# One chain of statistics for two norms in a six-block decoder on one core

## The chip, the cores and the metric

The kernel runs on one core of one Trainium2 chip. The metric is the device time of the whole program in microseconds (us), one launch, lower is better. Engines by their short names: PE is TensorE (matrix products and transposes), DVE VectorE, ACT ScalarE, POOL GpSimd, SP the queue that starts most DMAs.

## The reference

Six post-norm blocks follow each other on x of shape 4 x 256 x 256 (batch, positions, features): windowed attention, cross attention, experts, grouped attention, attention over a latent context of 1601 positions, and a last block that holds an attention and a mixture of experts. Only the join of the fifth and the sixth block matters here. The fifth ends in a layer norm; the sixth begins with an RMS norm (root mean square) of that layer norm's output:

```python
def _L1_xattn_ref(hidden_q, kv_c, Wq, w_kc_q, w_kc_kv, W_qr, W_kr, Wo):
    ...
    scores = jnp.einsum('bhsr,bhlr->bhsl', q_r, k_r)
    attn = jax.nn.softmax(scores, axis=-1)
    ctx_c = jnp.einsum('bhsl,bld->bhsd', attn, kv_r)
    ctx_lat = jnp.einsum('bhsd,hkd->bhsk', ctx_c, w_kc_kv)
    ctx = ctx_lat.transpose(0, 2, 1, 3).reshape(Bv, Sv, H * K)
    return ctx @ Wo.T

def _L1_ffn_ref(x, Wq, Wk, Wv, Wo, w_ln1, w_ln2, Wr, Wg, Wu, Wd):
    ...
    def _rmsnorm(x, w, eps=EPS):
        return x * jax.lax.rsqrt(jnp.mean(x * x, axis=-1, keepdims=True) + eps) * w
    ...
    xn = _rmsnorm(x, w_ln1)
    q = (xn @ Wq.T).reshape(b, s, NUM_HEADS, HEAD_DIM)
    ...
    x = residual + h @ Wo.T
    residual = x
    xn = _rmsnorm(x, w_ln2)
    moe_out = _moe(xn.reshape(-1, hid), Wr, Wg, Wu, Wd).reshape(b, s, hid)
    return residual + moe_out
...
x = _layernorm(x + _L1_xattn_ref(x, ctx_512, L1_xattn_Wq, L1_xattn_w_kc_q, L1_xattn_w_kc_kv, L1_xattn_W_qr, L1_xattn_W_kr, L1_xattn_Wo), axis=-1)
x = _layernorm(x + _L1_ffn_ref(x, L1_ffn_Wq, L1_ffn_Wk, L1_ffn_Wv, L1_ffn_Wo, L1_ffn_w_ln1, L1_ffn_w_ln2, L1_ffn_Wr, L1_ffn_Wg, L1_ffn_Wu, L1_ffn_Wd), axis=-1)

```

## The kernel before

x stays in SBUF as tile `X` (128 partitions, two tiles of 128 rows for each of the four batches b). Products want it transposed and split in two rounded halves, `XT_hi` and `XT_lo`. To hand a batch to the next block the kernel does the norm on DVE, transposes the normed rows on PE into a PSUM bank, lets ACT round the bank into `XT_hi` and lets DVE take the remainder into `XT_lo`.

**The names of the norm.** `row_stats` (L129 on) makes mean and variance of a batch's two row tiles (L132, L136). `first_guess` (L142, L145) and `newton` (L123, L125, L127) find one over the square root with integer and float steps on two columns of a small tile; three Newton rounds are needed. Each step waits for the one before it through a semaphore, `link`. `norm_vector` is the layer norm in four parts (part 0: statistics and guess, parts 1 to 3: a Newton round, and after the last the two passes that write the normed rows to `X`, L163). `rms_vector` is the RMS norm in the same four parts, with statistics of its own over the rows just normed, writing to `normed` (L183). Into the last block `enter_vector(b, part)` runs both one after the other, parts 0 to 7. `enter_scalar` keeps a copy of `X` in `x_in` on ACT (L249), `enter_tensor` transposes `normed` on PE (L193), `scaled_scalar` and `scaled_lower` write `XT_hi` (L227) and `XT_lo` (L233) with the norm's weight in.

**The latent block (name e).** 16 heads by 4 batches give N = 64 units. The loop index i runs to N + 2 as a software pipeline of eight steps per i: unit i gets its scores and exponentials, unit i-1 has its probabilities turned by PE (`turn`), rounded by ACT (`upper_pt`, L2504), taken the remainder of by DVE (`lower_pt`, L2571, "the probabilities' remainders"), and multiplied with the context by PE (`attend`). Unit i-2 ends its context (`lower_context`, L2576) and is projected out (`project_out`), and `add(i-3)` adds it to `X` (L2589). Every engine runs its own list in the order written; there is no scheduler. PE's `turn` of group g waits for the remainder of group g-2 (two banks, `tb_bank`), `attend` of a group waits for that group's remainder. The bank `aux` is shared by projections and the transposes of the entering norm. At i = 63 DVE runs `enter_vector(0, step)` after each step's other duties begin, at i = 64 `enter_vector(1, step)`.

**The last block's attention (name f)** begins when all 64 units are added. `narrow_attention` runs i from FIRST = -2 to LAST over 16 units: DVE takes row maxima (`maxima`, L1326 to L1329), adds their negatives to the queries (`lower_queries`, L1336), ACT takes one exponential over three banks per unit (L1250), PE makes scores, values and, beside them, the projections q, k and v of the coming batch. There the batches 2 and 3 enter: `enters(i)` says which parts of `enter_vector` DVE runs at step i, `enter_turns(i)` when PE transposes.

The lines that set the order at the end of e, on DVE:

```python
if i in (N - 1, N):
    b = i - N + 1
    if step == 0:
        dve.wait_ge(*x_added.at(N - BATCH + b + 1))
        if b == 1:
            scaled_lower(16 + b, b - 1, aux, 0)
    enter_vector(b, step)
```

## Time and profile before

| what | us |
|---|---|
| median of 3 runs | 1964.81 (1956.97 to 1965.35) |
| the profiled execution, its own time | 1970.6 |
| span of its trace | 1969.4 |
| PE busy in the span | 1807.6 (92%) |
| DVE busy in the span | 1312.9 (67%) |
| ACT busy in the span | 1080.3 (55%) |

The profiled execution took 1.2 us more than its span and 5.8 us more than the median. The page sorts the span into 40 slices; the stretch of this change lies in slices 33 to 35, from about 1620 to 1700 us after the span's start. A row of the timeline gives start, duration, engine, line, operation, output and inputs with their shapes, and in brackets how long the engine had sat idle and who released it. Two durations in a row can overlap by up to 0.1 us, since an engine may start an instruction before the one ahead has drained; so costs below are differences of starts where the rows allow it.

### The profile page before, as it was taken

Reading aid. Unit: us, or ns where it says so; the run is one execution under the profiler, and the core shown is the slowest. Engines: PE = TensorE matmul, PEld = TensorE weight load, DVE = VectorE, ACT = ScalarE, POOL = GpSimd, SP = SyncE. Lnnn points to the kernel's source line nnn. Section 1 sums busy time; section 2 is a strip of 40 time slices with the busy share of each in tenths; the row PEclk is TensorE's granted clock in tenths of the full one; section 3 lists DMA queues with packets and bytes.
Section 4 is the critical chain, followed back from the end, with each engine's and each line's share of the span. In section 5 each row is a group of like instructions: output and inputs, shape, how many; then the busy total and the mean of one; then the engine's idle time right before and its main releaser. Section 6 shows DMA issues by size and latency. Waiting matters only on the chain.

```text
span 1969.4 us, 41981 instructions
## 1 busy us (share of the span) xinstructions
PE 1807.6 (92%) x15695; PEld 1504.4 (76%) x15695; DVE 1312.9 (67%) x3373; ACT 1080.3 (55%) x2729; POOL 682.0 (35%) x671
## 2 busy tenths in 40 slices
PE   7999989869998899699999999999999997887995
PEld 6988976646656677599999999999999985764663
DVE  5677656742227666478888888888888887874223
ACT  4765663312213433378888888888888873431221
POOL 4643321232224522344433444443344430213221
PEclk8999999979999999899999999999999999996998
DMA  4000009322229000000000000000000002302223
GB/s 161 23 1 1 1 8 367 96 91 40 46 54 269 2 2 2 21 12 12 12 12 11 28 12 12 12 11 12 12 12 1 1 1 105 164 2 79 44 46 65
DMA packets 51861, 91.69 MB, mean 47 GB/s; under 512 B 4592, under 2 KB 43632, under 8 KB 49232
## 3 DMA queue, kind: packets, MB, share of 16 engines
q1 hardware_dynamic: 42928, 78.16, 11.9%
q0 software_dynamic: 8160, 10.29, 3.4%
q8 instruction: 130, 2.13, 0.4%
q10 hardware_dynamic: 576, 0.56, 0.1%
q14 instruction: 67, 0.55, 0.1%
HBM read 56.13 MB, written 32.87 MB: 45 GB/s over the span
## 4 chain that ended last, share of the span: by engine, by line
PE 77%; DVE 10%; ACT 5%; issue 3%; POOL 2%; DMA 2%; SPq 0%; ACTq 0%; DVEq 0%; POOLq 0%
PE bank L100 63%; PE bank L2399 9%; ACT d_PT L1250 2%; ACT landing L1250 1%; PE bank L1757 1%; PE bank L1082 1%; PE bank L447 1%; POOL c_rows L1637 1%; DVE tiny L125 1%; POOL g_rows L1637 1%; DVE a_t L647 1%; DVE e_PT_lo L2571 1%; PE bank L1736 1%; DVE tiny L127 1%; DVE X L163 1%
## 5 line engine op out<-in xcount | busy, mean ns | idle before, releaser
L2552 DVE TENSOR_REDUCE e_st<-bank 128x1 f32<-128x496 f32 (+2 forms) x512 | 292.0, 571 | 124.2 <-PE bank L100 123.2
L2489 ACT ACTIVATE e_P<-bank,e_st 128x496 f32<-128x496 f32 (+2 forms) x512 | 307.5, 601 | 96.3 <-DVE e_st L2556 94.0
L2571 DVE TENSOR_TENSOR e_PT_lo<-bank,e_PT_hi 128x512 fp32r<-128x512 f32 (+1 forms) x448 | 287.7, 642 | 0.0
L2399 PE MATMUL bank<-ident,e_P 128*128 128x128 f32 (+1 forms) x1664 | 259.9, 276 | 10.1 <-DVE e_PT_lo L2571 7.1
L2504 ACT CAST e_PT_hi<-bank 128x512 fp32r<-128x512 f32 (+1 forms) x448 | 248.5, 555 | 13.1 <-PE bank L2399 9.0
L100 PE MATMUL bank<-e_PT_hi,e_kv 128*128 128x256 f32 (+1 forms) x832 | 249.1, 320 | 0.0
L2399 PEld LDWEIGHTS bank<-ident,e_P 128*128 128x128 f32 (+1 forms) x1664 | 196.3, 141 | 36.6 <-issue 27.6
L100 PE MATMUL bank<-e_PT_lo,e_kv 128*128 128x256 f32 (+1 forms) x832 | 215.9, 280 | 0.0
L100 PE MATMUL bank<-e_KT,e_qk_hi 128*128 128x496 f32 (+2 forms) x512 | 200.1, 391 | 7.4 <-ACT e_P L2489 5.8
L100 PE MATMUL bank<-e_KT,e_qk_lo 128*128 128x496 f32 (+2 forms) x512 | 177.4, 347 | 0.0
L100 PEld LDWEIGHTS bank<-e_PT_lo,e_kv 128*128 128x128 f32 (+1 forms) x832 | 158.5, 191 | 2.4
L100 PEld LDWEIGHTS bank<-e_PT_hi,e_kv 128*128 128x128 f32 (+1 forms) x832 | 157.7, 190 | 2.6
L100 PE MATMUL bank<-mask_b,ident_b 128*128 128x128 bf16 (+1 forms) x871 | 122.8, 268 | 11.3 <-DVE d_nm L1329 6.9
L100 PEld LDWEIGHTS bank<-e_KT,e_qk_hi 128*128 128x128 f32 x512 | 96.4, 188 | 30.7 <-ACT e_P L2489 20.8
L2251 POOL TENSOR_TENSOR e_r<-x_in,e_ropeq 96x512 f32<-96x512 f32 x32 | 41.2, 1287 | 218.3 <-ACT x_in L2172 218.3
L2251 POOL TENSOR_TENSOR x_in<-x_in,e_ropeq 96x512 f32<-96x512 f32 x32 | 40.9, 1278 | 207.3 <-ACT x_in L2172 207.3
L100 PEld LDWEIGHTS bank<-mask_b,ident_b 128*128 128x128 bf16 x871 | 67.2, 100 | 47.9 <-issue 8.2
L2489 ACT ACTIVATION_READ_ACCUMULATOR e_P<-bank,e_st 128x1 f32 x512 | 102.6, 200 | 0.0
L1423 POOL TENSOR_SCALAR_AFFINE_SELECT landing<-landing 128x768 f32<-128x768 f32 x64 | 39.5, 642 | 169.7 <-ACT landing L1250 169.7
L100 PEld LDWEIGHTS bank<-e_KT,e_qk_lo 128*128 128x128 f32 x512 | 97.3, 190 | 0.1
L1250 ACT ACTIVATE d_PT<-bank 128x1536 f32<-128x1536 f32 x32 | 46.5, 1452 | 92.2 <-PE bank L100 92.2
L1250 ACT ACTIVATE landing<-bank 128x1536 f32<-128x1536 f32 x32 | 46.4, 1451 | 85.2 <-PE bank L100 85.2
(448 smaller groups left out, 5018.5 us busy)
## 6 DMA issues: line engine op xcount, KB each, us to landing
c_wall<-in_c_w SPq DMA_DIRECT2D x8, 1536.0 KB, 18.9
g_wall<-in_g_w SPq DMA_DIRECT2D x8, 1536.0 KB, 18.6
c_rows<-normed SPq DMA_DIRECT2D x9, 1040.0 KB, 12.8
g_rows<-normed SPq DMA_DIRECT2D x9, 1040.0 KB, 13.2
e_stage<-in_e_w SPq DMA_DIRECT2D x16, 416.0 KB, 3.2
c_xs<-c_rows SPq DMA_DIRECT2D x23, 130.0 KB, 2.1
g_xs<-g_rows SPq DMA_DIRECT2D x23, 130.0 KB, 2.1
landing<-in_a_wo SPq DMA_DIRECT2D x2, 1024.0 KB, 6.2
```

The lines of the kernel that those rows point to most:

```text
L100: return pe.matmul(o, a, b, start=start, stop=stop, skip_group_check=True)
L125: dve.tensor_tensor(s, s, v, ALU.mult).then_inc(link.sem, 1)
L127: dve.scalar_tensor_tensor(y, s, 1.5, y, ALU.add, ALU.mult).then_inc(link.sem, 1)
L1250: act.activation(PT[n % 2].rearrange("p a j n -> p (a j n)"), psum[:, B_BANK:B_BANK + 3, :].rearrange("p a n -> p (a n)"), ACT.Exp, scale= ...
L1423: last = pool.affine_select(blocks, blocks, pattern=pattern, compare_op=ALU.is_ge, fill=0.0, base=0, channel_multiplier=-1)
L1637: pool.indirect_dma_start(scratch[self.name][0][:, :], bass.IndirectOffsetOnAxis(ap=self.slots[:, n, k:k + 1], axis=0), self.payload[:, n, ...
L2251: pool.tensor_tensor(x1, v, self.ropeq[:, 0:2, :], ALU.mult)
L2399: last = pe.transpose(o[0:rows, c * SEQ + i * P:c * SEQ + (i + 1) * P], p[:, i, k0:k0 + rows], ident[:])
L2489: act.activation(Pm[u % 2][:, i, STARTS[j]:STARTS[j] + n], bank[score_bank[j]][:, 0:n], ACT.Exp, bias=s[:, i, 4:5], accum_out=s[:, i, j:j ...
L2504: act.copy(PT[at % PT_BUFS][0][0:rows, 0:n, :], bank[tb_bank[at % 2]][0:rows, 0:n * SEQ].rearrange("p (c n) -> p c n", c=n)).then_inc(*pt_ ...
L2552: last = dve.tensor_reduce(s[:, i, j:j + 1], bank[score_bank[j]][:, 0:PIECES[j]], AX.X, ALU.max)
L2571: dve.tensor_tensor(lo, bank[tb_bank[at % 2]][0:rows, 0:n * SEQ].rearrange("p (c n) -> p c n", c=n), hi.bitcast(F32), ALU.subtract).then_i ...
```

## The change

`enter_vector` no longer calls the two norms. It takes one set of statistics and makes both roots of them. With variance v and EPS = e, the layer norm's root is over v + e. The layer-normed row has mean 0 and mean square v / (v + e), so the RMS norm's root is over v / (v + e) + e; a reciprocal, a product and an addition on two columns make that second value beside the first. Guess and Newton rounds then run on four columns. The parts are five: 0 (statistics, both values, guess), 1, 2, 3 (a round each, the last followed by the passes to `X`), 4 (the passes to `normed`).

At the end of e, batch 0's parts run at i = 63 behind `lower_pt` of steps 3 to 7, not ahead of it from step 0. Its transposes go to a bank of the scores, idle by then, at step 2 of i = 64; ACT's copy of `X` is at step 1 and its rounding at step 2 of i = 64. Batch 1's part 0 runs behind the last `lower_pt` of i = 64, parts 1 and 2 at i = 65, and parts 3 and 4, its copy, transposes and halves move into FIRST of the block f. In f, batch 2's five parts are spread two, two, one over i = -1, 0, 1, and batch 3's one, two, one, one over i = 2 to 5. ACT keeps the first q, k, v products ahead of the entering copy there.

```diff
@@ -236,13 +236,37 @@
...
         def enter_vector(b, part):
-            if part < 4:
-                norm_vector(b, tiny[b], part)
-            else:
-                if part == 4:
-                    dve.wait_ge(x_normed, 16 + b + 1)
-                rms_vector(b, tiny[BATCH + b], part - 4, normed[b])
+            T = tiny[b]
+            var = T[:, 12:16].rearrange("p (t s) -> p t s", s=2)[:, :, 1]
+            v, y, s = T[:, 16:20], T[:, 20:24], T[:, 24:28]
+            if part == 0:
+                row_stats(b, T)
+                dve.wait_ge(link.sem, link.value)
+                dve.tensor_scalar(v[:, 0:2], var, EPS, None, ALU.add).then_inc(link.sem, 1)
+                dve.wait_ge(link.sem, link.step())
+                dve.reciprocal(s[:, 0:2], v[:, 0:2]).then_inc(link.sem, 1)
+                dve.wait_ge(link.sem, link.step())
+                dve.tensor_tensor(s[:, 2:4], s[:, 0:2], var, ALU.mult).then_inc(link.sem, 1)
+                dve.wait_ge(link.sem, link.step())
+                dve.tensor_scalar(v[:, 2:4], s[:, 2:4], EPS, None, ALU.add).then_inc(link.sem, 1)
+                link.step()
+                first_guess(v, y, s)
+            elif part < 4:
+                newton(v, y, s)
+            if part == 3:
+                dve.wait_ge(link.sem, link.value)
+                for i in range(2):
+                    normed_ = dve.tensor_scalar(X[:, 2 * b + i, :], X[:, 2 * b + i, :], T[:, 12 + 2 * i:13 + 2 * i],
+                                                y[:, i:i + 1], ALU.subtract, ALU.mult)
+                normed_.then_inc(x_normed, 1)
+            elif part == 4:
+                dve.wait_ge(x_normed, 16 + b + 1)
+                for i in range(2):
+                    scaled = dve.tensor_scalar(normed[b][:, i, :], X[:, 2 * b + i, :], y[:, 2 + i:3 + i], None, ALU.mult)
+                scaled.then_inc(xt_source, 1)
@@ -945,16 +969,20 @@
...
-                    if carried:
+                    if not entering:
                         return [(carried[i], k) for k in range(4)] if 0 <= i < len(carried) else []
+                    if i == FIRST:
+                        return [(entering[0], p) for p in (3, 4)]
                     if i < 2:
-                        return [(2, p) for p in range(3 * (i + 1), min(8, 3 * (i + 1) + 3))] if i > FIRST else []
-                    return [(3, 2 * (i - 2) + k) for k in range(2)] if i < 6 else []
+                        return [(2, p) for p in range(2 * (i + 1), min(5, 2 * (i + 1) + 2))]
+                    return [(3, p) for p in ((0,), (1, 2), (3,), (4,))[i - 2]] if i < 6 else []
...
-                    if carried:
+                    if not entering:
                         return [(carried[i - 1], TURN_BANK)] if 1 <= i <= len(carried) else []
+                    if i == FIRST:
+                        return [(entering[0], TURN_BANK)]
                     return [(2, TURN_BANK)] if i == 2 else [(3, TURN_BANK)] if i == 6 else []
@@ -1174,6 +1202,8 @@
...
                         if i == FIRST:
+                            if entering:
+                                enter_tensor(*enter_turns(FIRST)[0])
                             warm(9, B_BANK + 2)
@@ -1280,6 +1310,9 @@
...
                             routing.squash(0)
+                        if i == FIRST:
+                            for x in beside(i):
+                                side(*x)
                         if entering:
@@ -1291,7 +1324,7 @@
...
                             ahead.upper_kv(ahead.KEPT_BESIDE[i])
-                        for x in beside(i):
+                        for x in beside(i) if i > FIRST else []:
                             side(*x)
@@ -1386,6 +1419,9 @@
...
                         if i == FIRST:
+                            if entering:
+                                for b, part in enters(i):
+                                    enter_vector(b, part)
                             for x in beside(i):
@@ -1401,7 +1437,7 @@
...
                             side(*x)
-                        for b, part in enters(i):
+                        for b, part in enters(i) if i > FIRST else []:
                             if entering:
@@ -2291,6 +2327,8 @@
...
+            enter_bank = score_bank[0]
             KTb, kvb, w2, qr = latent.KTb, latent.kvb, latent.w2, latent.qr
@@ -2428,11 +2466,6 @@
...
-                    def norm_turn(b):
-                        aux_bank()
-                        enter_tensor(b, aux)
-                        free[0] = (xt_lo, 16 + b + 1)
@@ -2443,10 +2476,10 @@
...
                             half, j = divmod(step, 4)
-                            if step == 0 and i in (N, N + 1):
-                                norm_turn(i - N)
                             if v is not None and step < GROUPS:
                                 turn(v, step)
+                            if step == 2 and i == N:
+                                enter_tensor(0, enter_bank)
                             if step < LAG and w is not None and step - LAG + 8 < GROUPS:
@@ -2513,8 +2546,6 @@
...
                             half, j = divmod(step, 4)
-                            if step == 0 and i in (N, N + 1):
-                                scaled_scalar(16 + i - N + 1, i - N, aux, 0)
                             if u is not None:
@@ -2523,8 +2554,8 @@
...
                                 latent.keep_q(i + 2, bank[aux])
-                            if step == 4 and i in (N - 1, N):
-                                enter_scalar(i - N + 1)
+                            if step == 1 and i == N:
+                                enter_scalar(0)
                             if step == 6 and h < H and quarter < 3:
@@ -2536,6 +2567,8 @@
...
                                 norm_scalar(12 + BATCH, BATCH - 1, aux)
+                            if step == 2 and i == N:
+                                scaled_scalar(16 + 1, 0, enter_bank, 0)
                             if step == 7 and i + 2 < N:
@@ -2608,17 +2641,8 @@
...
                                 lower_qk(after)
-                            if step == 0 and i >= 3:
+                            if step == 0 and 3 <= i <= N + 1:
                                 add(i - 3)
-                            if i in (N - 1, N):
-                                b = i - N + 1
-                                if step == 0:
-                                    dve.wait_ge(*x_added.at(N - BATCH + b + 1))
-                                    if b == 1:
-                                        scaled_lower(16 + b, b - 1, aux, 0)
-                                enter_vector(b, step)
-                            elif i == N + 1 and step == 0:
-                                scaled_lower(16 + 2, 1, aux, 0)
                             if step == 6 and h < H and quarter < 3:
@@ -2631,6 +2655,18 @@
...
                                 norm_lower(12 + BATCH, BATCH - 1, aux)
+                            if i == N - 1 and step >= 3:
+                                if step == 3:
+                                    dve.wait_ge(*x_added.at(N - BATCH + 1))
+                                enter_vector(0, step - 3)
+                            if i == N and step == 3:
+                                scaled_lower(16 + 1, 0, enter_bank, 0)
+                            if i == N and step == 7:
+                                dve.wait_ge(*x_added.at(N - BATCH + 2))
+                                enter_vector(1, 0)
+                            if i == N + 1 and step in (2, 3):
+                                enter_vector(1, step - 1)
+                    add(N - 1)
@@ -2668,7 +2704,7 @@
...
             routing = Routing(scope, "g", 6, rows32, None)
-            after_f = narrow_attention("f", 5, 16, 16, 16, 0, after_e, "g", carried=(), entering=(2, 3),
+            after_f = narrow_attention("f", 5, 16, 16, 16, 0, after_e, "g", entering=(1, 2, 3),
                                        middle=True, wall=("g_w", wall, wall_in), routing=routing, spare=(11, 0))
```

The order of the instructions, without their waits, at three places. First DVE at i = 63, step 6, to i = 64 (`e_PT*_lo` are the probabilities' remainders, `tiny4` the RMS norm's small tile of batch 0, `tiny0` and `tiny1` those of the layer norms of batches 0 and 1). Before:

```order
L123 SCALAR_TENSOR_TENSOR tiny4<-tiny4 128x2
L125 TENSOR_TENSOR tiny4<-tiny4 128x2
L127 SCALAR_TENSOR_TENSOR tiny4<-tiny4 128x2
L183 TENSOR_SCALAR normed<-X,tiny4 128x256 x2
L2589 SCALAR_TENSOR_TENSOR X<-bank,e_st1,X 128x256 x2
L233 SCALAR_TENSOR_TENSOR XT_lo<-bank,ln_w,XT_hi 128x256 x2
L132 BN_STATS tiny1<-X 128x6 x2
L136 BN_AGGR tiny1<-tiny1 128x2 x2
L155 TENSOR_SCALAR tiny1<-tiny1 128x2
L142 TENSOR_SCALAR tiny1<-tiny1 128x2
L145 TENSOR_SCALAR tiny1<-tiny1 128x2
L2571 TENSOR_TENSOR e_PT1_lo<-bank,e_PT1_hi 128x512
```

And after:

```order
L123 SCALAR_TENSOR_TENSOR tiny0<-tiny0 128x4
L125 TENSOR_TENSOR tiny0<-tiny0 128x4
L127 SCALAR_TENSOR_TENSOR tiny0<-tiny0 128x4
L262 TENSOR_SCALAR X<-X,tiny0 128x256 x2
L268 TENSOR_SCALAR normed<-X,tiny0 128x256 x2
L2622 SCALAR_TENSOR_TENSOR X<-bank,e_st1,X 128x256 x2
L2604 TENSOR_TENSOR e_PT1_lo<-bank,e_PT1_hi 128x512
L2604 TENSOR_TENSOR e_PT2_lo<-bank,e_PT2_hi 128x512
L2609 TENSOR_TENSOR e_cx0_lo<-bank,e_cx0_hi 128x256
L2604 TENSOR_TENSOR e_PT3_lo<-bank,e_PT3_hi 128x512
L2604 TENSOR_TENSOR e_PT0_lo<-bank,e_PT0_hi 128x512
L233 SCALAR_TENSOR_TENSOR XT_lo<-bank,ln_w,XT_hi 128x256 x2
```

The remainders `e_PT1_lo` to `e_PT0_lo` of unit 63 now stand right behind the addition of unit 61; the wait for `XT_hi` at L233 moved behind four of them, and no statistics of batch 1 stand among them.

Second, DVE over the border of e and f, from the addition of unit 62 or 63 (`X<-bank,e_st*`) to f's first queries and maxima. Before:

```order
L2589 SCALAR_TENSOR_TENSOR X<-bank,e_st2,X 128x256 x2
L233 SCALAR_TENSOR_TENSOR XT_lo<-bank,ln_w,XT_hi 128x256 x2
L2576 TENSOR_TENSOR e_cx1_lo<-bank,e_cx1_hi 128x256
L2589 SCALAR_TENSOR_TENSOR X<-bank,e_st3,X 128x256 x2
L1305 TENSOR_TENSOR f_wq_lo<-landing,f_wq_hi 128x512
L1305 TENSOR_TENSOR f_wk_lo<-landing,f_wk_hi 128x512
L1305 TENSOR_TENSOR f_wv_lo<-landing,f_wv_hi 128x512
L1315 TENSOR_SCALAR f_q0<-bank,lanes 128x2x256 x2
L1326 TENSOR_REDUCE f_nm0<-bank 128x3
```

And after:

```order
L2622 SCALAR_TENSOR_TENSOR X<-bank,e_st3,X 128x256 x2
L1338 TENSOR_TENSOR f_wq_lo<-landing,f_wq_hi 128x512
L1338 TENSOR_TENSOR f_wk_lo<-landing,f_wk_hi 128x512
L1338 TENSOR_TENSOR f_wv_lo<-landing,f_wv_hi 128x512
L123 SCALAR_TENSOR_TENSOR tiny1<-tiny1 128x4
L125 TENSOR_TENSOR tiny1<-tiny1 128x4
L127 SCALAR_TENSOR_TENSOR tiny1<-tiny1 128x4
L262 TENSOR_SCALAR X<-X,tiny1 128x256 x2
L268 TENSOR_SCALAR normed<-X,tiny1 128x256 x2
L1348 TENSOR_SCALAR f_q0<-bank,lanes 128x2x256 x2
L1359 TENSOR_REDUCE f_nm0<-bank 128x3
```

Six instructions that end batch 1's norms (a Newton round, two double passes) now stand between f's weight remainders and its first queries `f_q0`.

Third, ACT in f at i = -1 to 1 (`landing<-bank` of 1536 columns is a unit's exponential, `f_k1` and `f_V1` the kept keys and values of batch 1). Before:

```order
L1250 ACTIVATE landing<-bank 128x1536
L249 COPY x_in<-X 128x512
L1231 ACTIVATE f_k1<-bank,lanes 128x2x256 x2
L1250 ACTIVATE landing<-bank 128x1536
L1506 CAST g_gate_hi<-landing 128x16
L1242 COPY f_V1<-bank 128x16x16 x2
```

And after:

```order
L1250 ACTIVATE f_q1<-bank,lanes 128x2x256 x2
L1280 ACTIVATE landing<-bank 128x1536
L1261 ACTIVATE f_k1<-bank,lanes 128x2x256 x2
L1280 ACTIVATE landing<-bank 128x1536
L1542 CAST g_gate_hi<-landing 128x16
L273 COPY x_in<-X 128x512
L1272 COPY f_V1<-bank 128x16x16 x2
L1280 ACTIVATE landing<-bank 128x1536
L227 ACTIVATE XT_hi<-bank,ln_w 128x256 x2
```

The copy `x_in<-X` of batch 2, which waits for the normed rows, moved from ahead of `f_k1` and the second exponential to behind them.

## Rows read from the trace of the kernel before

**Rows 1.** The page: span, busy time of PE, shares of the chain by engine

```profile
span 1969.4 us, 41981 instructions
...
PE 1807.6 (92%) x15695; PEld 1504.4 (76%) x15695; DVE 1312.9 (67%) x3373; ACT 1080.3 (55%) x2729; POOL 682.0 (35%) x671
...
PE 77%; DVE 10%; ACT 5%; issue 3%; POOL 2%; DMA 2%; SPq 0%; ACTq 0%; DVEq 0%; POOLq 0%
```

**Rows 2.** Windows: stretch, length, busy us (count) of PE, PEld, DVE, ACT, POOL; PEclk, DMA share, GB/s

```profile
1620.00:1640.00 20.00, 12.30 (x90) 10.21 (x88) 17.28 (x65) 11.31 (x30) 0.00 (x0) 1.00 0.01 1
1655.00:1660.00 5.00, 4.72 (x20) 3.13 (x21) 2.50 (x6) 1.66 (x3) 2.10 (x2) 0.66 0.15 51
1660.00:1680.00 20.00, 18.78 (x240) 15.50 (x242) 12.37 (x37) 5.23 (x8) 2.53 (x7) 1.00 0.91 371
1680.00:1700.00 20.00, 15.41 (x293) 12.22 (x286) 16.62 (x54) 8.61 (x13) 4.50 (x10) 1.00 0.65 272
1780.00:1800.00 20.00, 9.07 (x59) 7.51 (x60) 12.82 (x79) 2.73 (x6) 11.69 (x12) 0.50 0.39 134
```

**Rows 3.** Timeline of DVE, end of block e: start, duration, engine, line, operation, idle before

```profile
1620.69 0.88 DVE L2589 SCALAR_TENSOR_TENSOR X<-bank,e_st,X 128x256 f32<-128x256 f32 x2
...
1630.67 0.73 DVE L132 BATCH_NORM_STATS2 tiny<-X 128x6 f32<-128x256 f32 x2
...
1632.39 0.68 DVE L2571 TENSOR_TENSOR e_PT_lo<-bank,e_PT_hi 128x512 fp32r<-128x512 f32 x1
1632.99 0.15 DVE L123 SCALAR_TENSOR_TENSOR tiny<-tiny 128x2 f32<-128x2 f32 x1
...
1633.45 0.69 DVE L2571 TENSOR_TENSOR e_PT_lo<-bank,e_PT_hi 128x512 fp32r<-128x512 f32 x1
...
1634.84 0.15 DVE L123 SCALAR_TENSOR_TENSOR tiny<-tiny 128x2 f32<-128x2 f32 x1
...
1635.42 0.62 DVE L183 TENSOR_SCALAR normed<-X,tiny 128x256 f32<-128x256 f32 x2
1635.95 0.87 DVE L2589 SCALAR_TENSOR_TENSOR X<-bank,e_st,X 128x256 f32<-128x256 f32 x2
1638.57 0.88 DVE L233 SCALAR_TENSOR_TENSOR XT_lo<-bank,ln_w,XT_hi 128x256 fp32r<-128x256 f32 x2 [1.75 <-ACT XT_hi L227]
...
1644.66 0.74 DVE L163 TENSOR_SCALAR X<-X,tiny 128x256 f32<-128x256 f32 x2
...
1654.01 0.88 DVE L233 SCALAR_TENSOR_TENSOR XT_lo<-bank,ln_w,XT_hi 128x256 fp32r<-128x256 f32 x2 [1.68 <-ACT XT_hi L227]
...
1656.96 0.88 DVE L2589 SCALAR_TENSOR_TENSOR X<-bank,e_st,X 128x256 f32<-128x256 f32 x2 [1.74 <-PE bank L100]
```

**Rows 4.** Timeline of DVE, first units of block f

```profile
1661.29 1.41 DVE L1315 TENSOR_SCALAR f_q<-bank,lanes 128x512 f32<-128x512 f32 x2 [0.80 <-PE bank L100]
...
1670.99 0.56 DVE L1326 TENSOR_REDUCE f_nm<-bank 128x3 f32<-128x384 f32 x1 [2.59 <-PE bank L100]
...
1678.11 0.24 DVE L123 SCALAR_TENSOR_TENSOR tiny<-tiny 128x2 f32<-128x2 f32 x1
...
1681.89 0.55 DVE L1326 TENSOR_REDUCE f_nm<-bank 128x3 f32<-128x384 f32 x1
...
1693.59 0.74 DVE L132 BATCH_NORM_STATS2 tiny<-X 128x6 f32<-128x256 f32 x2
...
1696.52 0.55 DVE L1326 TENSOR_REDUCE f_nm<-bank 128x3 f32<-128x384 f32 x1
```

**Rows 5.** Timeline of ACT, block f, i = 0 and 1

```profile
1679.56 0.62 ACT L249 COPY x_in<-X 128x512 f32<-128x512 f32 x1 [2.51 <-DVE X L163]
...
1681.42 1.45 ACT L1250 ACTIVATE landing<-bank 128x1536 f32<-128x1536 f32 x1
```

**Rows 6.** Timeline of PE, block f: first scores and the maxima's turn of unit 2

```profile
1664.46 1.95 PE L100 MATMUL bank<-f_k,f_q 32*128 32x128 f32 x24
...
1683.01 0.41 PE L1082 MATMUL bank<-ident,f_nm 128*128 128x128 f32 x2 [1.10 <-ACT landing L1250]
```

## The prediction

> **What bounds the kernel now.** I read the page first, for the whole: PE is busy 1807.6 of 1969.4 us and holds 77% of the chain that ended last [rows 1]. An edit to DVE's small instructions can then pay only where DVE, not PE, sets the pace, so the second view is the windows over the stretch that the change touches. From 1620 to 1640 PE is busy 12.30 of 20 us and DVE 17.28; from 1680 to 1700 PE 15.41 and DVE 16.62; from 1660 to 1680 PE 18.78 [rows 2]. The end of the latent block is DVE's, the last block's first units are mixed.
>
> The third view is DVE's timeline from 1620.69, where it adds unit 60, to 1656.96, where it begins to add unit 63. Everything of block f waits for that last addition. Between these two starts lie 36.3 us. DVE has only three long waits there: 1.75 and 1.68 us for ACT's `XT_hi` ahead of the two L233, and 1.74 us for PE's last projection, 5.2 in all [rows 3]. The other 31.1 us are DVE's own list. What leaves the list should leave the time, unless the engines it feeds are right behind it. Ahead of each wait for `XT_hi` stands an addition, then PE's transposes and ACT's pass: a round trip over three engines with nothing queued on DVE beside it.
>
> **Part 1: one chain for two roots, end of e.** Removed, for each of two batches: the RMS norm's statistics and guess, from 1630.67 to 1632.39, 1.72 us; two Newton rounds of 0.46 (1632.99 to 1633.45) and one that is waited for, 0.58 (1634.84 to 1635.42) [rows 3]. That is 3.22 a batch, 6.44 for both. Added: a reciprocal, a product, an addition on two columns. The last Newton round is three dependent steps in 0.58, so 0.19 a step; three for each batch are 0.58, 1.16 for both. Four columns in place of two I cost at nothing: the duration of such a step is the start of an instruction, not its columns; its bounds are 0 and 0.01, since a whole pass of 256 columns in L183 takes 0.31, half of 0.62, and two columns of it are less than 0.01. The trace shows no reciprocal of two columns in these rows; bounds are the 0.15 of L123 and the 0.88 that a pair of L233 takes, and I take 0.19, since it reads two columns and not 512. Net: 5.28 us less.
>
> [...]
>
> **Part 2: what moves out of e.** Batch 1's last Newton round (0.58), its passes to `X` (0.74) and to `normed` (0.53, from 1635.42 to 1635.95 for batch 0) and one L233 (0.88) go to block f: 2.73 us [rows 3]. Parts 1 and 2 together take 8.0 us off DVE's list.
>
> **Part 3: the waits at the end of e.** The two waits for `XT_hi`, 3.43 us, go: batch 0's L233 now has four remainders ahead of it, 2.4 us at 0.60 each, and batch 1's is in f. What comes instead I walked through, each engine's list in its new order, with the durations of its rows and 0.04 to 0.15 us from one engine to the next. At i = 63 steps 0 to 3 DVE has no chain to fill its time and waits for PE's scores, about 1.0 in three pieces. At i = 64 the remainders wait for ACT's rounding, about 1.3 behind the transposes that moved between them, and 0.6 for the last group. The last projection still needs the last remainder's product, ACT's rounding and DVE's context remainder; batch 1's part 0 and two rounds stand in that gap as cover, and 0.9 of the old 1.74 stay. That makes 3.8 us of waiting in place of 5.2, 1.4 less. The bounds: as much waiting as before (0 gained), and none (5.2 gained). I stand near the lower one, because PE and ACT work in a ring with DVE there. End of e: 8.0 + 1.4 = 9.4 us less.
>
> ACT's copy of batch 0 moves from step 4 of i = 63 to step 1 of i = 64. It ran 0.6 us ahead of roundings that DVE was not yet ready for, so I cost both places at nothing; if DVE should wait for the roundings behind it, 0.6.
>
> **Part 4: the entry of f.** Batch 1's round and passes now stand ahead of the first queries. In the coordinates of before, DVE is free at 1660.49 (1661.29 less the 0.80 it waited) [rows 4]. The moved work, 0.58 + 0.74 + 0.53, ends at 1662.3, so L1315 starts 1.1 later. Who waits for it: PE's scores, which began at 1664.46 [rows 6], behind PE's own k and v products. The first half of 1.41 us is done at 1663.1, 1.3 us early. PE is the cover; without it 1.1 to 1.9 us are lost. L233 of batch 1 falls into the 2.59 us that DVE waits ahead of 1670.99 [rows 4]. PE's four transposes go between scores and filler products; they cost 0.4 on PE, half of it hidden by the wait for the maxima, 0.2 lost.
>
> **Part 5: f, i = -1 to 5.** At i = 0 DVE's chain ran from 1678.11 to the maxima of 1681.89, 3.8 us [rows 4]. Two rounds and the passes to `X` remain, 1.9. What follows is not DVE but ACT: it copied `x_in` at 1679.56 after 2.51 us of waiting for the normed rows, kept k and began the exponential at 1681.42 [rows 5]. With the copy behind the exponential, it starts when PE's scores are there. PE waited 1.10 for that exponential at 1683.01 [rows 6], so the gain is between 0 and 1.1; I take 1.0. At i = 2 batch 3's chain held the maxima from 1693.59 to 1696.52, 2.93 [rows 4]; part 0 alone is 1.72 + 2 x 0.19 = 2.1, so 0.8 less. Bounds 0 and 0.8. Later steps have room on DVE. Block f: 1.0 + 0.8 - 0.2 = 1.6 less.
>
> **Sum.** 9.4 + 1.6 = 11.0 us less, 0.56%. Against the profiled execution that is 1970.6 - 11.0 = 1959.6. That execution stood 5.8 above the median, so against the median 1964.8 - 11.0 = **1953.8 us**.
>
> **Rivals.** *The ring takes it back* (22%). PE turns a group, ACT rounds it, DVE takes the remainder, and PE may turn the next but one only then. For it: the new waits of part 3 are all in this ring, and DVE's 1632.39, 1633.45 are 1.06 apart while PE, ACT and the steps between them need about as long for a group. Against it: DVE waited 5.2 of 36.3 us before, none of it for a rounding of the probabilities. Price: 1.5 us more waiting than before and half of block f's gain, 8.0 - 1.5 + 0.8 = 7.3, 1957.5 us.
>
> *The entry of f is not covered* (8%). If the first scores wait for the queries, part 4 pays the whole 1.9 of moved work: 11.0 - 1.9 = 9.1, 1955.7 us.
>
> *More than forecast* (7%). If the i = 64 remainders follow each other without waiting, 1.9 us of part 3's waits go too: 12.9, 1951.9 us.
>
> *PE's clock falls and stays low* (3%), the one that ends slower. [...] Before, it was back at 1.00 from 1660 on. PE waits in more and other places after the change. If it stayed at the low level through 1660 to 1700, the 18.78 + 15.41 us of PE work there would double, 4.6 + 1.2 us of it into PE's idle time: 28 us more, 17 net, 1982 us. It decides from 11 us of PE work at the low level on. Against: there are eleven filler products ahead of block f, and f's PE work is dense. [...]
>
> **How the numbers follow.** The forecast has 60%. Its own range is 1951 to 1956. The range that should hold 8 in 10 takes in the ring's 1957.5, the uncovered entry and the waiting bounds of part 3, and the runs of before lie 8.4 us apart with a median of three: 1947 to 1960. A measurement of this kernel can tell about 0.5% from no change, here 9.8 us. The forecast clears that by 1.2 us only, so I give five sixths of its 60% and the 7% of "more" to faster: 0.57. The slower rival has 0.03, and 0.40 remains for no measurable change.
>
> **What would show it.** In the profile after: from the addition of unit 60 to that of unit 63 about 27 us in place of 36.3 (right within 26 to 28.5; the ring rival gives 30); no DVE wait for `XT_hi` in e; DVE waiting for PE's scores between the first remainders of unit 62; the first scores of f 7.5 us after the last addition of e starts (1656.96 to 1664.46), as before; the exponential of unit 1 about 1 us closer to the scores. The time would be wrong if another stretch, behind 1700, moved by more than 1 us, or if PE's clock differed over tens of microseconds.

## The result and the profile after

| | before | changed |
|---|---|---|
| median of 5 runs beside each other, us | 1964.81 | 1954.64 |
| lowest to highest, us | 1956.97 to 1965.93 | 1952.98 to 1956.66 |
| profiled execution, us | 1970.6 | 1954.62 |
| its span, us | 1969.4 | 1953.4 |

The ratio is 0.9951, with a 95% interval of 0.9933 to 0.9968: 0.5% faster. A second set of runs of the two kernels, with 28 runs of the kernel before and 7 of the changed one, gave 0.9950 (0.9926 to 0.9974). The forecast was 1953.8 us. A slip in the text ahead of it: seven of DVE's instructions (a round of three, two passes to `X`, two to `normed`) now stand between block f's weight remainders and its first queries, not six.

The page of the changed kernel answers to [rows 1]. PE is still the engine that is busy nearly all the time; DVE lost 56 instructions and 10 us of busy time.

```profile
span 1953.4 us, 41922 instructions
...
PE 1800.3 (92%) x15695; PEld 1498.6 (77%) x15695; DVE 1302.8 (67%) x3317; ACT 1080.6 (55%) x2729; POOL 682.1 (35%) x671
...
PE 77%; DVE 11%; ACT 5%; issue 3%; DMA 2%; POOL 2%; another core or an unknown queue 0%; SPq 0%; ACTq 0%; DVEq 0%; POOLq 0%
```

DVE's timeline at the end of block e in the changed kernel answers to [rows 3]. Columns: start, duration, engine, line, operation, and in brackets the idle time ahead of it with its releaser. L2622 is the addition of a unit (60, 61, 62 and 63 here), L2604 a remainder of the probabilities, L2609 the context's.

```profile
1617.65 0.88 DVE L2622 SCALAR_TENSOR_TENSOR X<-bank,e_st,X 128x256 f32<-128x256 f32 x2
1619.04 0.48 DVE L2585 TENSOR_REDUCE e_st<-bank 128x1 f32<-128x304 f32 x1 [0.51 <-PE bank L100]
...
1624.37 0.74 DVE L132 BATCH_NORM_STATS2 tiny<-X 128x6 f32<-128x256 f32 x2
...
1625.63 0.17 DVE L250 RECIPROCAL tiny<-tiny 128x2 f32<-128x2 f32 x1
1625.83 0.16 DVE L252 TENSOR_TENSOR tiny<-tiny 128x2 f32<-128x2 f32 x1
...
1631.36 0.87 DVE L2622 SCALAR_TENSOR_TENSOR X<-bank,e_st,X 128x256 f32<-128x256 f32 x2
...
1634.25 0.69 DVE L2604 TENSOR_TENSOR e_PT_lo<-bank,e_PT_hi 128x512 fp32r<-128x512 f32 x1 [0.50 <-ACT e_PT_hi L2537]
1635.48 0.69 DVE L2604 TENSOR_TENSOR e_PT_lo<-bank,e_PT_hi 128x512 fp32r<-128x512 f32 x1 [0.53 <-ACT e_PT_hi L2537]
1636.09 0.87 DVE L233 SCALAR_TENSOR_TENSOR XT_lo<-bank,ln_w,XT_hi 128x256 fp32r<-128x256 f32 x2
...
1638.79 0.42 DVE L2604 TENSOR_TENSOR e_PT_lo<-bank,e_PT_hi 65x256 fp32r<-65x256 f32 x1 [0.39 <-ACT e_PT_hi L2537]
1639.13 0.74 DVE L132 BATCH_NORM_STATS2 tiny<-X 128x6 f32<-128x256 f32 x2
...
1641.45 0.87 DVE L2622 SCALAR_TENSOR_TENSOR X<-bank,e_st,X 128x256 f32<-128x256 f32 x2
1642.24 0.41 DVE L2609 TENSOR_TENSOR e_cx_lo<-bank,e_cx_hi 128x256 fp32r<-128x256 f32 x1
...
1643.81 0.88 DVE L2622 SCALAR_TENSOR_TENSOR X<-bank,e_st,X 128x256 f32<-128x256 f32 x2
```

From the first of these rows to the last are 26.2 us, where [rows 3] have 36.3. The two waits for `XT_hi` and the wait for the last projection are gone. L233 follows a remainder without a gap. What is left are five waits, 2.2 us together.

**Marks, not spans.** The two profiled spans differ by 16.0 us, 6 more than the medians. The same instruction can be found in both traces, and the difference of its two starts can be followed through the program. 3.0 us of the 16.0 have come up by the addition of unit 60, in code that is the same in both. Between two executions of the changed kernel itself that place lies 4.9 us apart (1617.65 and 1622.59), and the difference comes in a few steps. The largest, 2.4 us, is between 765 and 794 us of the two. Here are windows from that stretch, first of the changed kernel, then of its second execution (run after_again below). Columns: stretch, length, busy us (and count) of PE, its weight loads, DVE, ACT, POOL, then the granted clock of PE, DMA share and GB/s.

```profile
780.00:790.00 10.00, 6.85 (x111) 4.63 (x104) 5.41 (x17) 3.86 (x4) 2.60 (x4) 1.00 0.01 2
```

```profile
783.00:793.00 10.00, 8.24 (x80) 5.42 (x72) 3.75 (x10) 2.34 (x4) 2.59 (x4) 0.69 0.00 0
```

The granted clock was 1.00 there in one execution and 0.69 in the other. The kernel before scatters in the same way: its 28 runs lie between 1957.3 and 1971.6 us, those under 1959 with a mean granted clock of 0.966 to 0.969 over the whole program, those from 1971.0 up with 0.958 to 0.962. So everything below is measured between marks: e is from the addition of unit 60 to that of unit 63, "entry" from there to the maxima of f's unit 0, and M1 to M6 from the maxima of unit 1 to those of unit 6.

| kernel, us | e | entry | M0 to M1 | M1 to M6 | all four |
|---|---|---|---|---|---|
| before | 36.27 | 9.49 | 4.54 | 30.16 | 80.46 |
| changed | 26.16 | 10.26 | 4.62 | 29.27 | 70.31 |
| changed, second execution | 26.51 | 9.27 | 4.62 | 29.27 | 69.67 |
| one_chain_old_places | 34.53 | 9.26 | 4.54 | 31.80 | 80.13 |
| two_chains_new_places | 29.52 | 11.74 | 6.30 | 27.71 | 75.27 |
| old_spread_in_f | 26.17 | 10.25 | 4.62 | 31.19 | 72.23 |
| list_plus_63 | 29.36 | 9.58 | 4.62 | 29.29 | 72.85 |
| list_plus_64 | 27.57 | 9.75 | 4.62 | 29.28 | 71.22 |
| passes_back_in_e | 27.99 | 9.26 | 4.62 | 29.27 | 71.14 |
| no_selection_unit_3 | 26.60 | 9.28 | 4.62 | 29.02 | 69.52 |
| tight_end | 25.87 | 9.27 | 4.62 | 29.30 | 69.06 |
| filled_gap | 26.19 | 9.26 | 4.62 | 29.28 | 69.35 |
| batch_3_later | 26.33 | 9.28 | 4.61 | 27.71 | 67.93 |
| three_together | 25.82 | 9.28 | 4.62 | 27.71 | 67.43 |

By the marks the change is worth 10.2 to 10.8 us. The entry's 9.3 or 10.3 us is the granted clock again: with the same work and the same 2.0 us wait of PE ahead of its last projection, the clock falls behind it in one execution, to 0.52 and 0.63, and stays at 1.00 in the other. The windows of the changed kernel from that wait on, then those of its second execution:

```profile
1641.80:1643.80 2.00, 1.09 (x8) 0.96 (x9) 1.74 (x9) 0.00 (x0) 0.00 (x0) 1.00 0.03 8
1643.80:1645.80 2.00, 2.00 (x7) 0.78 (x6) 1.24 (x3) 1.08 (x3) 1.05 (x1) 0.52 0.05 12
1645.80:1647.80 2.00, 2.00 (x10) 1.29 (x9) 1.93 (x6) 0.58 (x2) 2.00 (x4) 0.63 0.42 119
```

```profile
1647.10:1649.10 2.00, 1.10 (x8) 0.97 (x9) 1.73 (x9) 0.00 (x0) 0.00 (x0) 1.00 0.04 8
1649.10:1651.10 2.00, 1.97 (x11) 0.79 (x9) 1.24 (x3) 1.09 (x3) 1.06 (x1) 1.00 0.00 0
1651.10:1653.10 2.00, 1.57 (x13) 1.61 (x14) 1.92 (x6) 0.57 (x2) 2.00 (x4) 1.00 0.34 131
```

The trace of before has such a fall too, at the last projection of e. These are PE's rows there, the projection's first product and the fillers behind its six products, in the kernel before and then in one_chain_old_places, which has the same work at this place:

```profile
1655.28 0.58 PE L100 MATMUL bank<-e_wf_hi,e_cx_hi 128*128 128x256 f32 x1 [1.52 <-DVE e_cx_lo L2576]
...
1656.73 3.12 PE L100 MATMUL bank<-mask_b,ident_b 128*128 128x448 bf16 x11
```

```profile
1656.57 0.39 PE L100 MATMUL bank<-e_wf_hi,e_cx_hi 128*128 128x256 f32 x1 [1.51 <-DVE e_cx_lo L2598]
...
1657.39 2.25 PE L100 MATMUL bank<-mask_b,ident_b 128*128 128x448 bf16 x11
```

Six products took 1.45 us at a granted clock of 0.51 (1655 to 1657) and 0.82 us at 1.00. With it the addition of unit 63 comes 5.50 and 4.83 us behind that of unit 62, and the entry takes 9.49 and 9.26. So 0.7 us of the 36.27 and 0.2 of the 9.49 are the clock's. With both kernels at full clock (e 35.6 and 26.2, entry 9.3 in both) the change is worth 9.4 us in e, 0.8 in f and 10.2 in all, as the medians have it.

### The profile page after: what moved, and what is told of

Read it like the earlier page. It is cut to its first block, busy times and chain, and to the rows that moved or that the text cites. A ratio compares the mean times of both kernels' runs of the same rounds, so it can differ in the third digit from the quotient of the medians.

```text
span 1953.4 us, 41922 instructions
## 1 busy us (share of the span) xinstructions
PE 1800.3 (92%) x15695; PEld 1498.6 (77%) x15695; DVE 1302.8 (67%) x3317; ACT 1080.6 (55%) x2729; POOL 682.1 (35%) x671
## 4 chain that ended last, share of the span: by engine, by line
PE 77%; DVE 11%; ACT 5%; issue 3%; DMA 2%; POOL 2%; another core or an unknown queue 0%; SPq 0%; ACTq 0%; DVEq 0%; POOLq 0%
PE bank L100 64%; PE bank L2437 9%; ACT d_PT L1280 2%; ACT landing L1280 1%; PE bank L1110 1%; PE bank L1793 1%; DVE a_t L671 1%; DVE tiny L125 1%; PE bank L471 1%; POOL c_rows L1673 1%; PE bank L1772 1%; DVE tiny L127 1%; DVE tiny L132 0%; PE bank L193 0%; DVE e_PT_lo L2604 0%
## 5 line engine op out<-in xcount | busy, mean ns | idle before, releaser
L2604 DVE TENSOR_TENSOR e_PT_lo<-bank,e_PT_hi 128x512 fp32r<-128x512 f32 (+1 forms) x448 | 287.1, 641 | 1.4 <-ACT e_PT_hi L2537 1.4
L100 PE MATMUL bank<-mask_b,ident_b 128*128 128x128 bf16 (+1 forms) x871 | 123.6, 269 | 10.8 <-DVE d_nm L1362 6.6
L1280 ACT ACTIVATE d_PT<-bank 128x1536 f32<-128x1536 f32 x32 | 46.4, 1452 | 91.2 <-PE bank L100 91.2
L1280 ACT ACTIVATE landing<-bank 128x1536 f32<-128x1536 f32 x32 | 46.4, 1451 | 85.7 <-PE bank L100 85.7
```

The costliest lines, as they stand in the source:

```text
L100: return pe.matmul(o, a, b, start=start, stop=stop, skip_group_check=True)
L1280: act.activation(PT[n % 2].rearrange("p a j n -> p (a j n)"), psum[:, B_BANK:B_BANK + 3, :].rearrange("p a n -> p (a n)"), ACT.Exp, scale= ...
L2604: dve.tensor_tensor(lo, bank[tb_bank[at % 2]][0:rows, 0:n * SEQ].rearrange("p (c n) -> p c n", c=n), hi.bitcast(F32), ALU.subtract).then_i ...
```

## The experiments

**The chain alone, and the places alone.** The theory of the prediction: at the end of e DVE's own list sets the pace, and what leaves it leaves the time. The rival: the gain lies in the places, since the chains only filled waits. The first kernel is the one before with the new `enter_vector` and nothing moved. The second is the changed kernel with two chains again:

```diff
 # one_chain_old_places: the kernel before, its enter_vector replaced by the new one (five parts)
-                                enter_vector(b, step)
+                                if step < 5:
+                                    enter_vector(b, step)
 # two_chains_new_places: the changed kernel
+            if part < 4:
+                norm_vector(b, tiny[b], part)
+            else:
+                dve.wait_ge(x_normed, 16 + b + 1)
+                for k in range(4):
+                    rms_vector(b, tiny[BATCH + b], k, normed[b])
```

> The kernel before with the one chain for both roots and nothing moved: of each batch's eight steps at the end of the latent block the last three are empty. Own-list theory (what leaves DVE's list leaves the time): 5.3 us of list go between the additions of units 60 and 63, the waits for XT_hi stay, so 36.3 becomes about 31 us; in block f nothing, since ACT's copy still stands ahead of unit 1's exponential; about 5.3 us under the kernel before. Rival, places (the gain lies in the new places of the steps, and the chains only filled waits): 34 us or more in that stretch and under 2.5 us in all. Rival, ring: about 33 us, 3.5 us in all.

Measured: 1966.75 us median against 1966.52 beside it, ratio 1.0002 (0.9977 to 1.0027). In e 1.74 us are gained, of which 0.67 are the clock's at the last projection (above) and 1.07 the chain's, and between M1 and M6 1.64 are lost. DVE's timeline at the end of e in this kernel says why (L2593 is the remainder, L2611 the addition):

```profile
1635.42 0.69 DVE L2593 TENSOR_TENSOR e_PT_lo<-bank,e_PT_hi 128x512 fp32r<-128x512 f32 x1 [0.45 <-ACT e_PT_hi L2526]
1636.33 0.42 DVE L2593 TENSOR_TENSOR e_PT_lo<-bank,e_PT_hi 65x256 fp32r<-65x256 f32 x1 [0.22 <-ACT e_PT_hi L2526]
1638.07 0.88 DVE L2611 SCALAR_TENSOR_TENSOR X<-bank,e_st,X 128x256 f32<-128x256 f32 x2 [1.32 <-PE bank L100]
1640.70 0.88 DVE L233 SCALAR_TENSOR_TENSOR XT_lo<-bank,ln_w,XT_hi 128x256 fp32r<-128x256 f32 x2 [1.75 <-ACT XT_hi L227]
...
1650.69 1.25 DVE L2593 TENSOR_TENSOR e_PT_lo<-bank,e_PT_hi 128x512 fp32r<-128x512 f32 x2 [0.58 <-ACT e_PT_hi L2526]
1652.76 0.87 DVE L2611 SCALAR_TENSOR_TENSOR X<-bank,e_st,X 128x256 f32<-128x256 f32 x2 [0.82 <-PE bank L100]
...
1657.59 0.88 DVE L2611 SCALAR_TENSOR_TENSOR X<-bank,e_st,X 128x256 f32<-128x256 f32 x2 [1.07 <-PE bank L100]
```

In [rows 3] DVE ran without a gap from the remainders to these additions. Here it waits 3.4 us in five new places, for ACT's roundings and PE's projection: the RMS chain had been lying in a round trip of PE and ACT, and with 5.3 us of list gone that round trip left only 1.07 to be gained. The rival "places" holds, and the list theory falls for the old order.

> The changed kernel with the two chains of before (statistics, guess and three rounds again for the RMS norm, all in part 4) at the new places. Own-list theory: batch 0's chain puts 3.2 - 0.6 = 2.6 us back between the additions of 60 and 63 (26.2 becomes 28.8), batch 1's puts 2.6 ahead of f's first queries, where about 0.2 us of cover is left, so 2.4 us more from the last addition to the first maxima (10.3 becomes 12.7), and batch 2's and 3's at most 1 us in f: 5 to 6 us over the changed kernel, some 1960 us. Rival, places: as the changed kernel within 1.5 us, since what counted was the waits for XT_hi that went. Rival, entry well covered: the 2.6 us of the end of e alone, 1957 us.

Measured: 1961.73 us median, ratio 0.9973 (0.9954 to 0.9992), 7.4 over the changed kernel's 1954.29 in the same set. In e 3.0 more than the second execution of the changed kernel, all of them between units 60 and 61; the entry 2.5 and M0 to M1 1.7 more. The list theory holds for the new order, and the entry's cover was as small as given. The 1.7 us no theory had: PE was busy 0.03 of the 2 us from 1657 to 1659, while DVE's longer chain ran, and its granted clock was 0.57 and 0.58 from 1661 to 1665. 1.6 us come back between M1 and M6, of which below. By the marks that makes 5.6 us, within the 5 to 6 given, but only since two terms that nobody had given cancel. A plain repeat of the changed kernel stood in the same set as a yardstick:

> The changed kernel, nothing else, as the common yardstick of these runs: 26.2 us between the additions of units 60 and 63, 10.3 from there to the first maxima of block f, 9.5 from the maxima of unit 1 to its exponential, each within 0.3 us, if the differences of two traces are of the kernel and not of the execution; 1953 to 1957 us.

Measured: 1954.29 us median, ratio 0.9950; 26.51, 9.27 and 9.5 us. Two of the three marks repeat within 0.35. The entry does not: it was given as 10.3 and is 1.0 shorter, by the clock as shown above. Differences of under 0.4 in e, and of up to 1.0 in the entry, are thus not the kernel's.

So in e, against the 35.6 us of before at full clock, the places alone bring 6.1 us, the chain alone 1.1, and both 9.1 to 9.4: more than their sum.

**How much a microsecond of list costs.** Nine small steps more, at i = 63 or at i = 64:

```diff
+                            if i == N - 1 and step in (4, 5, 6):     # list_plus_64: i == N
+                                for _ in range(3):
+                                    dve.wait_ge(link.sem, link.value)
+                                    dve.tensor_scalar(tiny[1][:, 20:22], tiny[1][:, 20:22], 1.0, None,
+                                                      ALU.mult).then_inc(link.sem, 1)
+                                    link.step()
```

> The changed kernel with nine more dependent small steps on DVE (a product by 1.0 on four bytes' worth of columns of batch 1's small tile, 0.19 us from start to start, 1.7 us in all), three behind each of the remainders of steps 4, 5 and 6 at i = 63. Two of four bytes stand for two columns of 32 bits. List theory for that place (the remainders there start 1.06 us apart with no wait between them): 13.7 us between the additions of units 60 and 61 become 15.4. Rival, ring (PE, ACT and DVE take about 1.1 us for a group whatever DVE has between): 0.3 us or less of the first two groups' 1.2, so 14.3 to 14.6.

Measured (one run, 1959.47 us): 15.53 us from unit 60 to 61 in place of 13.70, 1.8 us for 1.7 added. DVE's list is the bound there, one for one. The 1.4 us that the rest of e took longer go with a granted clock of 0.50 and 0.65 from 1634.3 to 1638.3 and 0.56 from 1644.3 on.

> The same nine steps, 1.7 us of DVE's list, three behind each of the remainders of steps 4, 5 and 6 at i = 64, where DVE waits 0.39 us for ACT's rounding of the last group. List theory less the one wait in reach: 10.1 us between the additions of units 61 and 62 become 11.4. Rival, ring with slack: 10.7 or less. In either case the 2.4 us from there to the addition of unit 63 stay.

Measured (one run, 1955.82 us): 11.04 us from unit 61 to 62 in place of 10.09, so 0.95. Three such steps took 0.47 us from the first to the next operation, since that one doesn't wait for the third: 1.41 in all, less the wait of 0.39 that is gone, makes 1.02. List theory, with the price corrected. From unit 62 to 63 it was 2.81 and not 2.36: PE, after 2.98 us of waiting in place of 2.02, ran the last projection at a mean granted clock of 0.57 (1642.98 to 1644.30).

**Is f's entry covered?** The 1.9 us of batch 1's last round and passes back in e:

```diff
+                    enter_vector(1, 3)
+                    enter_vector(1, 4)
                     add(N - 1)
```

> The changed kernel with batch 1's last round and its passes to X and to the normed tile (1.9 us) put back from block f's entry to the end of the latent block, right ahead of the addition of unit 63. Theory that f's entry covers them: 26.2 us between the additions of units 60 and 63 become 28.1, and from there to block f's first maxima it stays at 9.3 to 10.3 us, so 1.9 us more in all. Rival, an uncovered entry: that second stretch falls by 1.1 to 1.9 us and the sum stays. Rival, cover at the end of e: DVE waits for PE's last projection there, and only what goes beyond it counts, under 1 us; the changed kernel's trace shows no such wait.

Measured (one run, 1953.91 us): 27.99 in e and 9.26 in the entry. PE's own work covers the moved steps in f, as the prediction had it; with them gone the entry is no shorter than the 9.27 of the changed kernel at full clock. In e, without a cover, they cost 1.83: the addition of unit 63 comes 4.19 us behind that of unit 62 in place of 2.36.

**Block f: where the steps of batches 2 and 3 stand.** First the former places:

```diff
-                        return [(2, p) for p in range(2 * (i + 1), min(5, 2 * (i + 1) + 2))]
-                    return [(3, p) for p in ((0,), (1, 2), (3,), (4,))[i - 2]] if i < 6 else []
+                        return [(2, p) for p in range(3 * (i + 1), min(5, 3 * (i + 1) + 3))]
+                    return [(3, 2 * (i - 2) + k) for k in range(2) if 2 * (i - 2) + k < 5] if i < 6 else []
```

> The changed kernel with the steps of batches 2 and 3 in block f at their former places (three parts of batch 2 at i = -1, the last two at i = 0; batch 3's two each at i = 2 and 3 and one at i = 4), so that ACT's copy of batch 2 stands ahead of unit 1's exponential again. Copy theory: from the maxima of unit 1 to that exponential 10.4 us in place of 9.5, all else the same, 0.9 us over the changed kernel. Rival, DVE's chain: with three parts in place of four steps' worth DVE is done in time, and the stretch stays at 9.5. Rival for i = 2: with parts 0 and 1 there, 0.5 us more ahead of the maxima of unit 4 if DVE's list paces them, nothing if the stall of 0.8 us in that list is a wait for POOL's selection that ends at its own time.

Measured: 1958.01 us median, ratio 0.9957 (0.9941 to 0.9973), M1 to M6 31.19 in place of 29.27. The copy's place is the larger part. ACT's timeline, first in the changed kernel and then with the former places (L1280 is the exponential, here unit 1's, L273 the copy of `x_in`, L1261 the keeping of k):

```profile
1664.87 1.45 ACT L1261 ACTIVATE f_k<-bank,lanes 128x512 f32<-128x512 f32 x2
1668.22 1.45 ACT L1280 ACTIVATE landing<-bank 128x1536 f32<-128x1536 f32 x1 [1.90 <-PE bank L100]
...
1669.66 0.62 ACT L273 COPY x_in<-X 128x512 f32<-128x512 f32 x1
```

```profile
1662.83 0.62 ACT L273 COPY x_in<-X 128x512 f32<-128x512 f32 x1 [3.03 <-DVE X L262]
1663.35 1.44 ACT L1261 ACTIVATE f_k<-bank,lanes 128x512 f32<-128x512 f32 x2
1664.69 1.45 ACT L1280 ACTIVATE landing<-bank 128x1536 f32<-128x1536 f32 x1
```

The maxima of unit 1 start at 1658.69 and 1653.75: the exponential follows 9.5 us behind them in the one, 10.9 in the other. The second number comes from the new part 0 too, which is three steps longer: unit 2's maxima wait 0.6 us for it here. And with parts 0 and 1 ahead of them at i = 2, unit 5's maxima start 0.5 later. The same two delays, 0.6 each, stand in one_chain_old_places, which lost 1.6 us between M1 and M6; another 0.5 lies between the maxima of units 5 and 6 and wasn't followed up. The new spread is worth 1.9 us, but 1.0 of it only mends what the longer part 0 costs.

**The stall at i = 2.** The prediction took batch 3's part 0 from 2.9 to 2.1 us. It takes 2.9 again. The changed kernel's timeline of DVE and POOL:

```profile
1681.97 1.23 POOL L1459 TENSOR_SCALAR_AFFINE_SELECT landing<-landing 128x768 f32<-128x768 f32 x2 [5.14 <-ACT landing L1280]
1682.06 0.81 DVE L254 TENSOR_SCALAR tiny<-tiny 128x2 f32<-128x2 f32 x1
1682.90 0.33 DVE L142 TENSOR_SCALAR tiny<-tiny 128x4 int32<-128x4 int32 x1
1683.26 0.17 DVE L145 TENSOR_SCALAR tiny<-tiny 128x4 int32<-128x4 int32 x1
1683.33 0.55 DVE L1359 TENSOR_REDUCE f_nm<-bank 128x3 f32<-128x384 f32 x1
```

POOL's causal selection of unit 3 begins, and two steps that take 0.17 elsewhere take 0.81 and 0.33. The kernel before shows the same, at the first steps of the Newton round that follows part 0 there:

```profile
1695.16 1.23 POOL L1423 TENSOR_SCALAR_AFFINE_SELECT landing<-landing 128x768 f32<-128x768 f32 x2 [5.14 <-ACT landing L1250]
1695.26 0.78 DVE L123 SCALAR_TENSOR_TENSOR tiny<-tiny 128x2 f32<-128x2 f32 x1
1696.08 0.33 DVE L125 TENSOR_TENSOR tiny<-tiny 128x2 f32<-128x2 f32 x1
```

Not every operation of DVE takes longer there: during the selection of 1664.81 to 1666.04 in the changed kernel the maxima L1361 and L1362 and the step L1369, which read a PSUM bank, take their usual 0.28, 0.41 and 0.41 us. With the selection left out for unit 3:

```diff
+                        if name == "f" and n == 3:
+                            pool.memset(nought[:], 0.0).then_inc(*selected.up())
+                            return
```

> The changed kernel, in which GpSimd leaves the causal selection of unit 3 of block f out (1.23 us; unit 3's probabilities keep their masked part) and clears 16 columns of a tile of its own in its place. Theory, DVE's small steps wait while GpSimd selects: the two long steps of batch 3's part 0 (0.81 and 0.33 in place of 0.17 each) are 0.17 and 0.17, part 0 takes 2.1 us and not 2.9, and the maxima of unit 5 start 0.5 to 0.8 us earlier, 23.9 to 24.1 us behind those of unit 1 in place of 24.6. Rival, the stall is DVE's or the data's own: both stay, at 24.6. Rival, DVE isn't what holds unit 5's maxima: the stall goes and the maxima stay.

Measured (one run, 1948.49 us):

```profile
1675.43 0.17 DVE L255 TENSOR_SCALAR tiny<-tiny 128x2 f32<-128x2 f32 x1
1675.51 0.14 POOL L1460 MEMSET nought<- 128x16 f32 x1 [5.30 <-ACT landing L1281]
1675.64 0.17 DVE L143 TENSOR_SCALAR tiny<-tiny 128x4 int32<-128x4 int32 x1
```

Both steps are back at 0.17, and unit 5's maxima come 23.84 us behind unit 1's in place of 24.64: 0.80 less. So beside POOL's selection these two steps take 0.80 us more, 1.14 in place of 0.34, and DVE does hold those maxima. How much of the 0.8 would reach the end isn't shown: unit 6's maxima come only 0.25 us earlier (29.02 in place of 29.27), but PE's granted clock was 0.50 from 1674 to 1676 in this run, and at the same place of the program, 1680 to 1682, the changed kernel has 1.00. In two_chains_new_places part 0 is three steps shorter and ends just ahead of the selection: it took 1.54 us, and that is most of the 1.6 us that came back there. What decides which operation is longer beside a selection isn't shown: there the statistics L132, which read `X` in SBUF, took 0.75 us from 1678.99, inside the selection of 1678.13 to 1679.36, and 0.74 from 1669.45, with no selection beside them.

**Better places.** Three edits to the changed kernel, each aimed at one wait or hold that its trace shows:

```diff
 # tight_end
-                                enter_vector(1, 0)
-                            if i == N + 1 and step in (2, 3):
-                                enter_vector(1, step - 1)
+                                row_stats(1, tiny[1])
+                            if i == N + 1 and step == 0:
+                                enter_vector(1, 10)      # variance plus EPS, reciprocal
+                            if i == N + 1 and step == 2:
+                                enter_vector(1, 11)      # the rest of part 0
+                                enter_vector(1, 1)
                     add(N - 1)
+                    enter_vector(1, 2)
 # filled_gap
                             if step == 7 and w is not None:
+                                if i == N + 1:
+                                    warm(8, score_bank[2])
                                 project_out(w)
 # batch_3_later
-                    return [(3, p) for p in ((0,), (1, 2), (3,), (4,))[i - 2]] if i < 6 else []
+                    return [(3, p) for p in ((), (0,), (1, 2), (3, 4))[i - 2]] if i < 6 else []
```

> The changed kernel with batch 1's part 0 cut in pieces, so that it no longer stands ahead of the last context's remainder: statistics in the wait for unit 62's projection, two steps behind its addition, the rest with one round behind the context's remainder, the second round behind the addition of unit 63. In the changed kernel's trace the context's rounding is ready at 1641.1 us and its remainder starts at 1642.24. Theory, DVE's list holds that remainder: it starts as ACT is done, PE's last projection too, and the addition of unit 63 starts 1.1 us earlier, so 25.1 us (25.4 where PE's clock is low in that stretch) in place of 26.2 (26.5) between the additions of units 60 and 63, and from there to block f's first maxima 9.3 to 10.3 as before. Rival, the addition of unit 62 comes later since its projection does: under 0.4 us. Rival, the second round is in the way of block f's entry: 1.1 us gained and up to 0.6 us given back there.

Measured: 1947.05 us median against 1956.73 of the kernel before beside it, on another chip (ratio 0.9953, 0.9933 to 0.9973). Between units 60 and 63 are 25.87 us, where 25.1 to 25.4 were given. The addition of unit 63 starts 4.29 us behind the last remainder of the probabilities, and in the changed kernel 5.02: 0.7 us earlier, not 1.1. PE's projection is 0.9 earlier, and the seven steps that now stand behind the context's remainder run until 1636.4, so the addition follows them and not the projection. The entry stays at 9.27, with the second round in DVE's wait there.

> The changed kernel with eight filler products on PE (448 columns each, into a score bank that nobody reads any more) in the 2.0 us that it waits ahead of its last projection. Two traces of the changed kernel differ there: in one the granted clock fell to 0.52 and 0.63 behind that wait, with 10.3 us from the last addition to the first maxima of block f, in the other it stayed at 1.00, with 9.3. Theory, that wait brings the fall about in some executions: with it filled the stretch is 9.3 us in the profiled run, with the clock at 1.00, and the median falls by 0 to 1 us. Rival, the fillers delay the projection: the addition of unit 63 comes 0.2 us or more later, 2.6 us behind that of unit 62 in place of 2.36. Rival, the fall has its cause elsewhere: 10.3 is seen again.

Measured: 1942.98 us median (0.9946, 0.9923 to 0.9969). Clock at 1.00, entry 9.26, the addition of unit 63 2.37 behind that of unit 62. The fillers cost nothing. That they keep the clock up isn't shown: 9.3 came in tight_end and batch_3_later of the same set without them too. The three ratios of this set, 0.9946 to 0.9955, are no better than the 0.9951 of the change, so what each edit is worth rests on its marks alone.

> The changed kernel with batch 3's steps one unit later: none at i = 2, part 0 at i = 3, parts 1 and 2 at i = 4, 3 and 4 at i = 5. In the changed kernel's trace unit 5's scores are there at 1680.4 us, DVE starts its maxima at 1683.33 behind part 0, and PE waits 1.43 us for them. Theory, DVE's list holds unit 5 here: its maxima start 2.9 us earlier (21.7 behind those of unit 1 in place of 24.6), of which PE's wait passes 1.4 on: unit 6's maxima 27.9 in place of 29.3 behind those of unit 1, and it stays so to the end of block f. Rival, the room is used up at the next units: unit 6's maxima 1.4 earlier, unit 8's less than 0.5. Rival, part 0 at i = 3 holds unit 6's maxima in turn: nothing gained.

Measured: 1944.65 us median (0.9955, 0.9938 to 0.9971). Unit 5's maxima 21.82 behind unit 1's in place of 24.64, unit 6's 27.71 in place of 29.27, and unit 7's the same 1.56 earlier. DVE's timeline, unit 5's maxima right behind f's output, and part 0 after them, ending in the wait for unit 6's scores:

```profile
1672.30 0.43 DVE L1379 TENSOR_TENSOR f_o<-bank,f_inv 128x256 f32<-128x256 f32 x1
1672.74 0.56 DVE L1359 TENSOR_REDUCE f_nm<-bank 128x3 f32<-128x384 f32 x1
...
1675.13 0.74 DVE L132 BATCH_NORM_STATS2 tiny<-X 128x6 f32<-128x256 f32 x2
...
1678.63 0.56 DVE L1359 TENSOR_REDUCE f_nm<-bank 128x3 f32<-128x384 f32 x1 [1.26 <-PE bank L100]
```

> The changed kernel with the three edits that moved a mark the right way, together: batch 1's part 0 cut in pieces around the last context's remainder, four filler products on PE in the 1.1 us that are left ahead of its last projection, and batch 3's steps one unit later in block f. Theory, they add up, since each acts at a wait of its own: 12.1 us between the additions of units 61 and 63 (12.45 in the changed kernel at full clock of PE with 10.09 + 2.36, 12.81 in its other trace), 9.3 from the last addition to block f's first maxima with the clock at 1.00, and unit 6's maxima 27.7 behind those of unit 1 in place of 29.3: 2.5 us under the changed kernel, so a ratio to the kernel before of 0.9935 to 0.994. Rival, the earlier end of the latent block brings the clock's fall about somewhere behind it: one of the three stretches by 0.7 us or more longer than given.

Measured: 1941.98 us median (1939.47 to 1947.07, 6 runs) against 1956.68 beside it, ratio 0.9930 (0.9904 to 0.9956), where 0.9935 to 0.994 was given. Four fillers in place of eight, for the shorter gap. 12.10 us between units 61 and 63, entry 9.28, M1 to M6 27.71, as given, and 67.43 over the four stretches where the changed kernel has 69.67 to 70.31. It is faster than the kernel before by its interval, and by the marks 2.2 to 2.9 us faster than the change; the intervals of the two overlap, so the times alone don't tell them apart.

## Why the prediction came out right, and where its steps did not

**The end of e.** Forecast 9.4 less and about 27 us left; 10.1 less and 26.2 (26.5) left, and 9.4 less when the 0.7 of low clock in before is taken off. The range of 26 to 28.5 held, the ring rival's 30 did not come, and there is no wait for `XT_hi`.

The sum fits better than its two terms, and that is luck. By the idle times in the rows, the waits fell from 5.2 to 2.2 us: 3.0 less, 2.3 without the clock, where 1.4 was given. What is left is list: 7.1 less, where 8.0 was given. The prediction took each moved or added step at its price in the old order. In the new one batch 1's two rounds stand back to back and take 1.24 us (1642.57 to 1643.81), where they took 1.04 with a remainder in the place of a wait, its part 0 grew by 0.8 and not 0.6, and a pair of passes counts by the distance of starts, 0.66 and 0.80, not by durations of 0.74 and 0.88.

The two terms were also written as if each stood by itself. They don't. The step "what leaves the list should leave the time, unless the engines it feeds are right behind it" had its exception in this very place: in the old order they were, and the chain alone brings 1.1 us for 5.3 of list. Only with the round trips taken out of DVE's way does list count one for one (1.8 for 1.7 at i = 63). The walk through all lists was made for the new order, so this mistake did not enter the sum.

**The waits.** Given as 3.8 us, read as 2.2. The waits at i = 63 were given as 1.0 and are 0.75, those for roundings as 1.9 and are 1.4. The mis-sized piece is the last projection: 0.9 of 1.74 was to stay, and nothing did, since batch 1's part 0 and rounds fill it. They overfill it: tight_end shows 0.7 us to be had by cutting them up.

**The entry of f.** No loss beyond the 0.2 for PE's transposes was given. At full clock it is 9.27, and 9.26 with the old entry (one_chain_old_places; the 9.49 of before hold 0.2 of low clock), and M0 to M1 is 0.08 longer. The rival of an uncovered entry falls by passes_back_in_e. The mark "first scores 7.5 us behind the last addition" reads 8.3 in one execution and 7.3 in the other, by the clock.

**The copy on ACT.** Given as 1.0 at the exponential of unit 1. It came: 10.43 us behind the maxima of unit 1 before, 9.53 after, so 0.9. The working left out that part 0 became longer by the three added steps and stands ahead of unit 2's maxima, which costs 0.6; the new spread with two parts in place of three makes up for it.

**i = 2.** Given as 0.8, and this is the step that failed: 9.21 us between the maxima of units 4 and 5 before and after. The 2.93 us of [rows 4] were compared with a sum of bare steps, 2.1, but they held 0.8 of stall beside POOL's selection (0.78 and 0.33 in the rows of 1695.26 and 1696.08 above, where such steps take 0.15 and 0.16). Without the round, part 0 meets the same selection and takes the same 0.8 more; only steps of equal kind were exchanged. Three added steps took the place of the round that left. The forecast for block f, 1.6, was thus 0.8 too high: at full clock f gives 0.0 at the entry, 0.1 back from M0 to M1 and 0.9 from M1 to M6. With e as forecast, 9.4, that is the whole distance from the 11.0 given to the 10.2 measured.

**More than forecast, and the clock.** The rival of remainders without waits didn't come: three of them wait at i = 64. The rival of a clock that stays low through 1660 to 1700 didn't come: it was back at 1.00 from 1647.8 on in the changed kernel. Its low level is the 0.50 in the last of [rows 2]. That PE's work would take twice as long at that level was the author's estimate, and no run shows it: the products below took 1.7 times as long. What decides whether the clock falls behind a wait stays open. The sentence on what would make the prediction wrong, "another stretch behind 1700 moved by more than 1 us", was badly put. Several did between the two profiled executions, by 1.4 to 1.8 us each and one of them the other way, 2.8 us in sum. The first, between 1739.9 and 1746.5 us of the changed kernel, is the clock's: 24 products of unit scores took 3.36 us before, at a granted clock of 0.50, and 1.93 after, at 0.98. The others weren't followed up. For such a small change marks on both sides of it should have been named, and not a whole trace. For the price of a step the prediction went by the rows, 0.19 us from start to start, and that was the one to take: the three added steps start 0.20 us apart (1625.43, 1625.63, 1625.83) with durations of 0.17, 0.17 and 0.16, and an operation that waits for none of them starts 0.08 us behind such a step (1626.43 and 1626.51).

## What to carry over

A long chain of small steps may be filler in a round trip of other engines. Before its length is counted as a gain, the same list must be walked without it in its old places: here the chains of both batches were worth 1.1 us at the end of e there, and in the new places batch 0's alone is worth 3.0. Take the round trip off the engine first, then shorten its list. And where two executions of one kernel differ by more than the change, compare the starts of the same instruction in both traces on either side of the edit.

## What was not expected of the hardware

- Beside POOL's selection of unit 3 (1681.97 to 1683.20 us in the changed kernel) two of DVE's small steps on an SBUF tile, L254 and L142, took 0.81 and 0.33 us; with that selection left out (no_selection_unit_3) they took 0.17 each. In the kernel before, L123 and L125 took 0.78 and 0.33 beside the selection of 1695.16. The maxima L1361 and L1362 and the step L1369, which read a PSUM bank, took 0.28, 0.41 and 0.41 us during the selection of 1664.81 in the changed kernel, and the same from 1684.67 on with no selection beside them. In two_chains_new_places the last step of part 0 starts at 1690.26, 0.10 us ahead of the selection of 1690.36, and part 0 took 1.54 us. It took 2.14 with three steps more and no selection, and 2.93 in the changed kernel with both: 0.60 for the steps and 0.79 for the stall.
- PE's granted clock fell to 0.52 and 0.63 behind the wait of 2.02 us ahead of e's last projection in the changed kernel, and stayed at 1.00 behind the same wait, 2.00 us, in its second execution; the entry took 10.26 and 9.27 us. Over the program the same instruction lay up to 4.9 us apart in these two executions, of which the largest step, 2.4 us, goes with 1.00 in the one and 0.69 in the other over 10 us. The scatter of the 28 runs of the kernel before, 14 us, goes with the mean granted clock: 0.966 to 0.969 in the five under 1959 us, 0.958 to 0.962 in the five from 1971.0 up.
- A reciprocal of two columns (L250 in the changed kernel) took 0.17 us, as the small steps around it did with 0.16 and 0.17, beside 1.75 for one of 256 columns (L1375).
- Three small steps that wait for each other took 0.47 us in list_plus_64 (1637.04 to 1637.51), where what follows doesn't wait for them, and 0.58 in the changed kernel (1629.47 to 1630.05), where it does. The expectation of list_plus_64 had counted 0.58 everywhere.
